# q, k and shift of the attention in two fp32r parts, with even and odd heads in opposite row halves of TensorE

## The chip, the core and the metric

One core of one Trainium2 chip runs the kernel. The metric is the device time of one execution in microseconds; a time is the median of several runs.

## The reference

One layer with gated cross-attention and a gated mixture of experts, on x of 4 x 512 x 256 in fp32. Cut to what matters:

```python
xn = layernorm(x)                                   # B, N, C = 4, 512, 256
q, k, v = split(xn @ w_qkv.T)                       # 16 heads of 16
k, v = concat([extra_k, k]), concat([extra_v, v])   # 512 context keys ahead: 1024 keys
attn = softmax((q * D**-0.5) @ k.T) @ v
x = x + tanh(g_xattn) * (attn @ w_proj.T + b_proj)
xf = layernorm(x)
scores = softmax(xf @ router_w)                     # 8 experts, top 2, capacity 256 tokens each
for k in range(2):
    out += dispatch(xf, top_expert[k], w1, w2) * weight[k]   # gelu(xe @ w1) @ w2
x = x + tanh(g_ffn) * (out + bias)
```

## The kernel before

All five engines have their programs written out by hand, with semaphores between them. There are two phases: attention with the routing of each batch (the kernel's first two thirds), then the eight experts.

**Projections.** For each batch b, VectorE (DVE) normalises x into `xn`; TensorE (PE) transposes it, projects v (L1172, kept in `v_stash` for all batches), then q and k in four tiles of 128 rows (L1181). q and k are not exact enough in one bf16 number, so each is cut into three bf16 parts: ScalarE (ACT) writes the fp32 value and its high part (L709, L710) and q's middle part (L714), DVE subtracts (`cut_q` L868, `cut_k` L875 to L877), GpSimd (POOL) makes q's last part (L552) and does the same for the context's keys (L523 to L526). SyncE (SP) stores the parts to HBM (`q_parts`, `k_parts`; L325, L335) and loads them back group by group (`load_group`, L372 and L375). This trip gives the layout for the matmuls: six pairs of parts (`PAIRS`) stacked over 96 rows of `q6` and `k6`, so that one matmul with 96 rows adds the six products.

**Attention.** A group is one batch's four heads (16 groups). The softmax needs the maximum of each row of scores before it. `max_scores` (L1131) makes the scores of one head and 128 queries against 1024 keys in two matmuls, and DVE's `row_max` (L886) reduces them; that is one unit, 16 to a group. The 16 maxima of a group are transposed (L1146), negated by ACT (L679), cut in three bf16 parts by POOL (`cut_max`) and copied by SP (`shift_rows`, L355) into rows 96 to 98 of `q6`, where `k6` holds ones. So the 99 rows of the scores matmul (L1217: 128 keys by 512 queries, keys in the partitions) give scores less their maximum, and ACT's exp (L742) goes straight into `pexp`. The values matmul (L1231) takes `pexp` in fp32: four heads in four column quarters of PE, 32 columns each (16 values and ones for the sum), 512 queries.

**The order.** `steps_at(c)` lists what every engine does in step c of 256. A step has the scores of two heads for one tile of keys, and each pair of steps the values of the tile before. At odd steps come two maximum units, of the group 24 steps ahead (`LEAD`). Scores go into PSUM banks 4 and 5 and wait for the exp that frees them; maxima go in turn to banks 0 and 1 or 2 and 3; values accumulate in bank 6; bank 7 serves transposes and the routing of the batch before, whose steps are listed by `ROUTE_AT`. `UNITS_AFTER` puts the first 24 units between the projections of batches 2 and 3. The last 24 steps have no maximum units.

**Experts.** From about 560 us: for each expert, two layers in which every fp32 number is split in two fp32r parts, and three of the four products are made (L1362, L1374).

## Time and profile before

| | us |
|---|---|
| median of 3 runs | 760.73 |
| lowest and highest | 758.24, 762.64 |
| span of the profiled execution | 760.0 |
| PE, DVE, ACT, POOL busy in it | 664.7, 502.8, 442.6, 260.2 |
| first exp starts at | 101.48 |
| step 8 starts, step 232 starts | 121.85, 492.55 |

The profiled execution's own time is its span, 760.0 us, which lies between the runs. Busy is the union of an engine's instructions; matmuls are pipelined and their records overlap, so that PE's busy share says when it had work in it and not how fast that went. In the rows below, "x4" is a count, and a bracket at the end names the idle time before the instruction and what ended it. PEld is PE's weight load, which can run beside a matmul.

### The profile page before, as it was taken

Reading aid. Unit: us, or ns where it says so; the run is one execution under the profiler, and the core shown is the slowest. Engines: PE = TensorE matmul, PEld = TensorE weight load, DVE = VectorE, ACT = ScalarE, POOL = GpSimd, SP = SyncE. Lnnn points to the kernel's source line nnn. Section 1 sums busy time; section 2 is a strip of 40 time slices with the busy share of each in tenths; the row PEclk is TensorE's granted clock in tenths of the full one; section 3 lists DMA queues with packets and bytes.
Section 4 is the critical chain, followed back from the end, with each engine's and each line's share of the span. In section 5 each row is a group of like instructions: output and inputs, shape, how many; then the busy total and the mean of one; then the engine's idle time right before and its main releaser. Section 6 shows DMA issues by size and latency. Waiting matters only on the chain.

```text
span 760.0 us, 12556 instructions
## 1 busy us (share of the span) xinstructions
PE 664.7 (87%) x3756; PEld 345.4 (45%) x3756; DVE 502.8 (66%) x770; ACT 442.6 (58%) x790; POOL 260.2 (34%) x300
## 2 busy tenths in 40 slices
PE   0879659999998999999999999996259999999994
PEld 0544212333242223343233333222149988999893
DVE  7588687887878878878878778803424654445640
ACT  1444226777766767766677766686125675455750
POOL 5258760001111270120441020612235444665443
PEclk9989889999999999999999999999569999999998
DMA  8979927443224054403423400103061554454222
GB/s 218 308 139 278 237 83 226 63 64 64 36 30 64 24 124 63 63 17 46 91 78 42 63 1 1 58 26 111 15 214 21 149 160 102 113 150 126 48 24 28
DMA packets 59017, 71.58 MB, mean 94 GB/s; under 512 B 7947, under 2 KB 47988, under 8 KB 58976
## 3 DMA queue, kind: packets, MB, share of 16 engines
q1 hardware_dynamic: 52256, 61.50, 34.7%
q0 software_dynamic: 6720, 9.61, 6.4%
q8 instruction: 16, 0.26, 0.2%
q14 instruction: 25, 0.20, 0.1%
HBM read 47.51 MB, written 24.22 MB: 94 GB/s over the span
## 4 chain that ended last, share of the span: by engine, by line
PE 39%; issue 28%; DVE 13%; POOL 8%; DMA 4%; ACT 3%; SPq 3%; POOLq 0%; DVEq 0%; ACTq 0%
PE ps L1362 12%; PE ps L1374 11%; DVE mx L886 5%; PE ps L1231 4%; PE ps L1217 3%; PE ps L1131 3%; ACT pexp L742 2%; POOL slot_rows L618 2%; PE ps L1181 2%; DMA q<-neg_parts 1%; DVE qk L875 1%; POOL neg_parts L490 1%; DMA q_parts<-parts 1%; DMA ctxk<-ctx_kT 1%; DVE xn L854 1%
## 5 line engine op out<-in xcount | busy, mean ns | idle before, releaser
L886 DVE TENSOR_REDUCE mx<-ps 128x1 f32<-128x1024 f32 x256 | 300.9, 1219 | 69.4 <-PE ps L1131 67.9
L742 ACT ACTIVATE pexp<-ps 128x512 f32<-128x512 f32 x512 | 276.0, 596 | 97.8 <-PE ps L1217 93.1
L1217 PE MATMUL ps<-q,k 99*128 99x512 bf16 x512 | 160.3, 387 | 4.6 <-ACT pexp L742 2.7
L1131 PE MATMUL ps<-k,q 96*128 96x512 bf16 x512 | 136.7, 383 | 17.9 <-DVE mx L886 17.3
L1231 PE MATMUL ps<-pexp,v_ones 128*32 128x512 f32 x1024 | 138.9, 615 | 0.7 <-ACT pexp L742 0.6
L1217 PEld LDWEIGHTS ps<-q,k 99*128 99x128 bf16 x512 | 42.9, 98 | 138.9 <-ACT pexp L742 118.9
L793 ACT ACTIVATE hid<-ps 128x512 f32<-128x512 f32 x64 | 38.4, 599 | 90.4 <-PE ps L1362 84.0
L1131 PEld LDWEIGHTS ps<-k,q 96*128 96x128 bf16 x512 | 47.1, 98 | 89.8 <-DVE mx L886 35.9
L490 POOL TENSOR_TENSOR neg_parts<-neg_m,held_p 16x128 bf16<-16x128 f32 x32 | 12.4, 389 | 206.5 <-ACT neg_m L679 205.2
L478 POOL TENSOR_TENSOR held_p<-held_p 128x1 f32<-128x1 f32 x70 | 28.5, 408 | 137.6 <-ACT prj L679 70.8
L1094 DVE TENSOR_TENSOR hid_lo<-hid,hid_hi 128x512 fp32r<-128x512 f32 x64 | 44.2, 691 | 43.3 <-ACT hid_hi L795 43.3
L1374 PE MATMUL ps<-w_hi,hid_hi 128*128 128x256 f32 x256 | 72.5, 283 | 0.0
L1374 PE MATMUL ps<-w_hi,hid_lo 128*128 128x256 f32 x256 | 72.1, 281 | 0.0
L1374 PE MATMUL ps<-w_lo,hid_hi 128*128 128x256 f32 x256 | 71.9, 281 | 0.0
L584 POOL TENSOR_TENSOR w_lo<-w_raw,w_hi 128x1024 fp32r<-128x1024 f32 x16 | 38.3, 2413 | 83.9 <-ACT w_hi L687 83.9
L646 POOL DMA_INDIRECT out<-y_sb,tok_u x32 | 50.1, 1564 | 9.2 <-issue 9.2
L1362 PE MATMUL ps<-xeT_hi,w_hi 128*128 128x512 f32 x128 | 51.1, 399 | 0.6 <-DVE xeT_lo L1070 0.6
L1362 PE MATMUL ps<-xeT_hi,w_lo 128*128 128x512 f32 x128 | 50.9, 398 | 0.0
L1362 PE MATMUL ps<-xeT_lo,w_hi 128*128 128x512 f32 x128 | 50.9, 397 | 0.0
L1087 DVE TENSOR_SCALAR y_sb<-ps,xe 128x256 f32<-128x256 f32 x32 | 15.4, 482 | 51.2 <-PE ps L1374 51.2
L1374 PEld LDWEIGHTS ps<-w_lo,hid_hi 128*128 128x128 f32 x256 | 48.7, 190 | 0.0
L1374 PEld LDWEIGHTS ps<-w_hi,hid_lo 128*128 128x128 f32 x256 | 48.6, 190 | 0.0
(139 smaller groups left out, 773.2 us busy)
## 6 DMA issues: line engine op xcount, KB each, us to landing
w_raw<-w SPq DMA_DIRECT2D x16, 1024.0 KB, 7.3
k<-k_parts SPq DMA_DIRECT2D x96, 128.0 KB, 4.8
q<-q_parts SPq DMA_DIRECT2D x96, 64.0 KB, 4.3
slot_rows<-empty SPq DMA_DIRECT2D x4, 1036.0 KB, 10.8
xe<-slot_rows SPq DMA_DIRECT2D x7, 518.0 KB, 4.5
k_parts<-c_parts SPq DMA_DIRECT2D x12, 256.0 KB, 6.1
q_parts<-parts SPq DMA_DIRECT2D x12, 256.0 KB, 4.3
k_parts<-parts SPq DMA_DIRECT2D x12, 256.0 KB, 4.7
```

The costliest lines, as they stand in the source:

```text
L478: return pool.tensor_tensor(held_p[:, k:k + 1], held_p[:, 9:10], held_p[:, 9:10], ALU.mult)
L584: pool.tensor_tensor(lo, raw, hi, ALU.subtract).then_inc(w1_lo, 1)
L646: pool.indirect_dma_start(out=out, out_offset=bass.IndirectOffsetOnAxis(ap=tok_u[k][:, s:s + 1], axis=0), in_=y_sb[k][:, s, :], in_offset= ...
L742: act.activation(buf[:, 2 * pair + j, :], scores_bank(c, j), ACT.Exp).then_inc(exp_done, 1)
L793: act.activation(hid[:, f % 4, :], bank(2 + f % 4), ACT.Gelu_apprx_tanh).then_inc(h_out, 1)
L886: dve.reduce_max(mx[:, group % 2, j:j + 1], bank(2 * (u % 2), 2).rearrange("p a t -> p (a t)"), AX_X).then_inc(max_done, 1)
L1094: dve.tensor_tensor(hid_p[1][:, f, :], hid[:, f % 4, :], hid_p[0][:, f, :], ALU.subtract) \
L1131: mm = pe.matmul(bank(2 * (u % 2) + half), q6[0:KROWS, head, qt * P:(qt + 1) * P], k6[0:KROWS, head, half * 512:(half + 1) * 512], start=T ...
L1217: pe.matmul(scores_bank(c, j), k6[0:AROWS, head, kt * P:(kt + 1) * P], q6[0:AROWS, head, :], start=True, stop=True).then_inc(st_ready, 1)
L1231: mm = pe.matmul(bank(6)[j * 2 * D:(j + 1) * 2 * D, :], v_ones[:, n, g % G * HG + j, :], pexp[n % NP][:, j, :], start=(n == 0), stop=(n == ...
L1362: mm = pe.matmul(bank(2 + f % 4), w1_p[k][a][:, c, f * P:(f + 1) * P], xeT[b][:, c, :], start=(c, a, b) == terms[0], stop=(c, a, b) == ter ...
L1374: mm = pe.matmul(bank(6 + s % 2)[:, 0:C], hid_p[a][:, f, s * P:(s + 1) * P], w2_p[k][b][:, f, :], start=(f, a, b) == terms[0], stop=(f, a, ...
```

## The change

q, k and the shift are cut into two fp32r parts in place of three bf16 parts, so there are three pairs of parts (48 rows, and 50 with the shift) in place of six. With 64 rows a head takes half of PE's rows: even heads lie in rows 0 to 63 of `q6` and `k6`, odd heads in rows 64 to 127. A step's two scores matmuls are now two heads of one half, and its maximum unit (one per step, not two each second step) is of a head of the other half; they are issued in turn. Values are done for 256 queries in each step, not 512 every second step. In the projections q and k come before v, ACT normalises batches 1 to 3, POOL subtracts for batches 1 to 3 and DVE for batch 0 straight out of PSUM; the first loads are issued earlier, `fill_slots` later, and 16 and 8 units lie in the projections of batches 2 and 3. The diff, cut to its core:

```diff
-NPART = 3
-PAIRS = [(0, 0), (0, 1), (0, 2), (1, 0), (1, 1), (2, 0)]
+NPART = 2
+PAIRS = [(0, 0), (0, 1), (1, 0)]
 KROWS = len(PAIRS) * D
 AROWS = KROWS + NPART
+HALF = P // 2
+HP = H // 2
 EPS = 1e-5
 ROOT_SEED = 1597463007.0
 NEWTON = 3
...
-UNITS_AFTER = {B - 2: (2, 2, 2, 2, 2), B - 1: (2, 2, 2, 4, 4)}
+UNITS_AFTER = {B - 2: (3, 3, 3, 3, 2, 2), B - 1: (2, 2, 2, 2, 0, 0)}
 NP = 4
+def unit_at(u):
+    g, j = u // SLOTS_PER_GROUP % G, u % SLOTS_PER_GROUP
+    half, at = 1 - j % 2, j // 2
+    return half, g * HG // 2 + at // QT, at % QT, half * SLOTS_PER_GROUP // 2 + at
 def steps_at(c):
     s, p, g = c % SLOTS_PER_GROUP, c % PERIOD, c // SLOTS_PER_GROUP
     behind = 1 <= g <= NGROUP
-    late = int(c > STEPS - LEAD + 1)
-    if behind and s == 1 + late:
+    if behind and s == 2:
         yield "copy_out", g - 1
     if c < STEPS:
         yield "scores", c
-    if 2 <= c <= STEPS + 1 and s % 2 == late:
-        yield "values", (s // 2 - 1) % KT
-    if s % 2 and c + LEAD < STEPS:
-        yield "max", c + LEAD - 1
+    if c + LEAD < STEPS:
         yield "max", c + LEAD
+    if 2 <= c <= STEPS + 1:
+        yield ("values0", "values1")[c % 2], (s // 2 - 1) % KT
...
-        k6 = sb("k6", [P, H, NKEY], BF16, phase1)
-        q6 = sb("q6", [P, H, T], BF16, phase1)
+        k6 = sb("k6", [P, HP, NKEY], F32R, phase1)
+        q6 = sb("q6", [P, HP, T], F32R, phase1)
...
+                    for half in range(2):
+                        row = half * HALF + KROWS + i
+                        sp.dma_start(q6[row:row + 1, HG // 2 * g:HG // 2 * (g + 1), :].bitcast(F32)
+                                     .rearrange("o j (q t) -> o (j q) t", t=P),
+                                     neg_parts[half * 8:(half + 1) * 8, i, :].bitcast(F32)).then_inc(shift_in[g], 16)
...
+                cols = slice(HG // 2 * g, HG // 2 * (g + 1))
+                for half in range(2):
+                    for r, (pq, pk) in enumerate(PAIRS):
+                        row = half * HALF + r * D
+                        for six, dram, part in ((q6, q_dram, pq), (k6, k_dram, pk)):
+                            heads = dram[bass.ds(b, 1), part, HG * D * g:HG * D * (g + 1), :] \
+                                .rearrange("a (j p d) t -> p d (a j) t", p=2, d=D)
+                            sp.dma_start(six[row:row + D, cols, :].bitcast(F32), heads[half]).then_inc(qk_in[g], 16)
...
+            store_ctx(0)
+            store_qk(0)
+            load_ctxk(1)
+            wait_stored(0)
+            load_group(0, 0)
+            load_group(0, 1)
+            store_ctx(1)
             sp.dma_start(b_row[:, :], b_proj.broadcast_to([P, C])).then_inc(consts_in, 16)
             sp.dma_start(bias_row[:, :], bias.broadcast_to([P, C])).then_inc(consts_in, 16)
             sp.dma_start(w_p[:, :, :], w_projT.rearrange("(k p) n -> p k n", p=P)).then_inc(consts_in, 16)
             sp.wait_ge(empty_done, 1)
             sp.dma_start(w_r[:, :, 0:E], router_w.rearrange("(k p) n -> p k n", p=P)).then_inc(consts_in, 16)
-            sp.dma_start(v_stash[:, 0, :, :, :].rearrange("p b t c -> p (b t) c"),
-                         ctx_v.rearrange("b (t p) c -> p (b t) c", p=P)).then_inc(vctx_in, 16)
-            store_ctx(0)
-            fill_slots(0)
-            fill_slots(1)
-            store_qk(0)
-            wait_stored(0)
-            load_group(0, 0)
-            store_ctx(1)
+            load_ctxk(2)
             store_qk(1)
-            load_group(0, 1)
+            load_group(0, 2)
             store_ctx(2)
-            load_group(0, 2)
+            load_ctxk(3)
+            load_group(0, 3)
             store_qk(2)
-            load_group(0, 3)
             store_ctx(3)
             shifts.step()
             shift_rows(0)
             store_qk(3)
-            fill_slots(2)
-            fill_slots(3)
+            for piece in range(4):
+                fill_slots(piece)
...
+            def cut_qk(b, half):
+                at = slice(2 * half, 2 * half + 2)
+                pool.wait_ge(hi_done, b * 4 + 2 * half + 2)
+                pool.tensor_tensor(qk[:, at, :], qk[:, at, :], qk_hi[:, at, :].bitcast(F32), ALU.subtract) \
+                    .then_inc(lo_done[half], 1)
...
+            pool.wait_ge(xn_done, 1)
+            cut_ctx(0)
+            pool.memset(v_ones[:, :, :, D:2 * D], 1.0)
+            cut_ctx(1)
+            cut_qk(1, 0)
+            cut_qk(1, 1)
             pool.wait_ge(vctx_in, 16)
-            pool.wait_ge(qkv_out, 6 + 2)
+            pool.wait_ge(v_out, 2)
             for g in range(G):
                 set_v(0, g)
-            batch(B - 1)
-            last_part(B - 1)
-            pool.wait_ge(qkv_out, 6 * B + 2)
+            cut_ctx(2)
+            cut_qk(2, 0)
+            cut_qk(2, 1)
+            cut_ctx(3)
             turn.step()
             cut_max()
+            cut_qk(3, 0)
+            cut_qk(3, 1)
...
+            def normalise(b):
+                act.wait_ge(xnT_ready, 2 * b)
+                for t in range(QT):
+                    at = b * QT + t
+                    ins = act.activation(xn[:, t, :], x_sb[:, at, :], ACT.Identity, bias=shift0[:, at:at + 1],
+                                         scale=rstd[:, at:at + 1])
+                ins.then_inc(xn_done, 1)
+            def project(b):
                 for k in range(2):
                     act.wait_ge(xnT_ready, b * 2 + (k + 1))
                     act.activation(xnT[:, k, :], bank(6 + k), ACT.Copy).then_inc(xnT_done, 1)
+                    if b == B - 1 and k == 0:
+                        turn_max()
+                for m in range(4):
+                    if b and m % 2 == 0:
+                        act.wait_ge(parts_out[m // 2], b * (NPART * 16))
+                    act.wait_ge(qkv_ready, b * 6 + (m + 1))
+                    src, scale = bank(m if b == 0 else 4 + m % 2), D ** -0.5 if m < 2 else 1.0
+                    if b:
+                        act.activation(qk[:, m, :], src, ACT.Copy, scale=scale)
+                    act.activation(qk_hi[:, m, :], src, ACT.Copy, scale=scale).then_inc(hi_done, 1)
+                if b + 1 < B:
+                    if b == 0:
+                        act.wait_ge(norm_done, 1)
+                    normalise(b + 1)
                 for j in range(2):
...
+                    act.wait_ge(qkv_ready, b * 6 + (j + 5))
+                    act.activation(v_stash[:, 1, b, 2 * j:2 * j + 2, :].rearrange("p t c -> p (t c)"),
+                                   bank(6 + j), ACT.Copy).then_inc(v_out, 1)
...
+            def cut_first(half):
+                at = slice(2 * half, 2 * half + 2)
+                dve.wait_ge(hi_done, 2 * half + 2)
+                if half == 0:
+                    dve.scalar_tensor_tensor(out=qk[:, at, :], in0=bank(0, 2), scalar=D ** -0.5,
+                                             in1=qk_hi[:, at, :].bitcast(F32), op0=ALU.mult, op1=ALU.subtract) \
+                        .then_inc(lo_done[0], 1)
+                else:
+                    dve.tensor_tensor(qk[:, at, :], bank(2, 2), qk_hi[:, at, :].bitcast(F32), ALU.subtract) \
+                        .then_inc(lo_done[1], 1)
...
+            def max_scores(u, i, at):
+                half, col, qt, _ = unit_at(u)
+                rows = slice(half * HALF, half * HALF + KROWS)
+                if at == 0:
+                    g = u // SLOTS_PER_GROUP
+                    if u % SLOTS_PER_GROUP == 0:
+                        pe.wait_ge(qk_in[g % G], (i + (g // G + 1)) * (4 * 16 * len(PAIRS)))
+                    if u >= 2:
+                        pe.wait_ge(max_done, unit.at(-1))
+                mm = pe.matmul(bank(2 * (u % 2) + at), q6[rows, col, qt * P:(qt + 1) * P],
+                               k6[rows, col, at * 512:(at + 1) * 512], start=True, stop=True)
+                if at == 1:
+                    mm.then_inc(s_ready, 1)
+                    unit.step()
...
+            def project(b):
                 def units(point):
-                    if counts:
-                        for _ in range(counts[point]):
-                            max_scores(unit.n)
+                    for _ in range(UNITS_AFTER[b][point] if b in UNITS_AFTER else 0):
+                        for at in range(2):
+                            max_scores(unit.n, 0, at)
                 pe.wait_ge(xn_done, b + 1)
-                pe.wait_ge(qkv_out, b * 6 + 2)
+                if b:
+                    pe.wait_ge(v_out, 2 * b)
                 for k in range(2):
+                    if b == B - 1 and k == 1:
+                        turn_max(0, first=True)
+                        pe.wait_ge(misc_free, 1)
                     for t in range(QT):
                         mm = pe.transpose(bank(6 + k)[:, t * P:(t + 1) * P], xn[:, t, k * P:(k + 1) * P], ident[:, :])
                     mm.then_inc(xnT_ready, 1)
                 pe.wait_ge(xnT_done, b * 2 + 2)
+                for m in range(4):
+                    if b:
+                        pe.wait_ge(hi_done, b * 4 + m - 1)
+                    for k in range(2):
+                        mm = pe.matmul(bank(m if b == 0 else 4 + m % 2), w_qkv[:, k, m * P:(m + 1) * P], xnT[:, k, :],
+                                       start=(k == 0), stop=(k == 1))
+                    mm.then_inc(qkv_ready, 1)
+                    units(m)
                 for j in range(2):
                     for t in range(2):
                         for k in range(2):
                                            xnT[:, k, (2 * j + t) * P:(2 * j + t + 1) * P], w_qkv[:, k, 2 * C:3 * C],
                                            start=(k == 0), stop=(k == 1))
                     mm.then_inc(qkv_ready, 1)
...
+                    units(4 + j)
+            for b in range(B):
+                if b == B - 2:
+                    for half in range(2):
+                        pe.wait_ge(lo_done[half], 1)
                 project(b)
-            pe.wait_ge(k_ones, 16)
-            for b, counts in UNITS_AFTER.items():
-                project(b, counts)
-            pe.wait_ge(qkv_out, 6 * (B + 1))
+            pe.wait_ge(k_ones, 32)
+            pe.wait_ge(hi_done, 4 * B)
+            pe.wait_ge(v_out, 2 * B)
...
+                            rows = slice(pair * HALF, pair * HALF + AROWS)
                             if s == 0:
-                                pe.wait_ge(shift_in[g % G], (i + (g // G + 1)) * (16 * NPART))
+                                pe.wait_ge(shift_in[g % G], (i + (g // G + 1)) * (2 * 16 * NPART))
                             for j in range(2):
-                                head = g % G * HG + 2 * pair + j
+                                col = g % G * HG // 2 + j
                                 if c == STEPS - LEAD + 1 and j == 0:
                                     pe.wait_ge(max_done, STEPS)
                                     pe.wait_ge(exp_done, st.at(-3))
                                 elif 1 <= c <= STEPS - LEAD:
                                     pe.wait_ge(exp_done, st.at(-1))
-                                pe.matmul(scores_bank(c, j), k6[0:AROWS, head, kt * P:(kt + 1) * P], q6[0:AROWS, head, :],
+                                pe.matmul(scores_bank(c, j), k6[rows, col, kt * P:(kt + 1) * P], q6[rows, col, :],
                                           start=True, stop=True).then_inc(st_ready, 1)
                                 st.step()
-                        elif what == "values":
-                            g = (c - (3 if c > STEPS - LEAD else 1)) // SLOTS_PER_GROUP
-                            if n == 0:
-                                group.step()
-                                pe.wait_ge(v_set, group.at())
-                                if c >= SLOTS_PER_GROUP:
-                                    pe.wait_ge(o_copied, group.at(-1))
-                            pv.step()
-                            pe.wait_ge(exp_done, pv.at() * HG)
-                            for j in range(HG):
-                                mm = pe.matmul(bank(6)[j * 2 * D:(j + 1) * 2 * D, :],
-                                               v_ones[:, n, g % G * HG + j, :], pexp[n % NP][:, j, :],
-                                               start=(n == 0), stop=(n == KT - 1))
-                            mm.then_inc(pv_done, 1)
+                                if c + LEAD < STEPS:
+                                    max_scores(c + LEAD, i, j)
+                        elif what in ("values0", "values1"):
+                            g, half = (c - 2) // SLOTS_PER_GROUP, c % 2
+                            if half == 0:
+                                if n == 0:
+                                    group.step()
+                                    pe.wait_ge(v_set, group.at())
+                                    if c >= SLOTS_PER_GROUP:
+                                        pe.wait_ge(o_copied, group.at(-1))
+                                pv.step()
+                                pe.wait_ge(exp_done, pv.at() * HG)
+                            at = slice(half * T // 2, (half + 1) * T // 2)
+                            for hh in range(HG):
+                                slot = 2 * (hh % 2) + hh // 2
+                                mm = pe.matmul(bank(6)[hh * 2 * D:(hh + 1) * 2 * D, at],
+                                               v_ones[:, n, g % G * HG + hh, :], pexp[n % NP][:, slot, at],
+                                               start=(n == 0 and half == 0), stop=(n == KT - 1),
+                                               skip_group_check=True)
+                            if half == 1:
+                                mm.then_inc(pv_done, 1)
```

## Rows read from the trace of the kernel before

**Rows 1.** The page's busy tenths of PE, 40 slices of 19 us.

```profile
PE   0879659999998999999999999996259999999994
```

**Rows 2.** The page's groups: line, engine, tiles, forms, count | busy, mean ns | idle.

```profile
L886 DVE TENSOR_REDUCE mx<-ps 128x1 f32<-128x1024 f32 x256 | 300.9, 1219 | 69.4 <-PE ps L1131 67.9
L742 ACT ACTIVATE pexp<-ps 128x512 f32<-128x512 f32 x512 | 276.0, 596 | 97.8 <-PE ps L1217 93.1
...
L1131 PE MATMUL ps<-k,q 96*128 96x512 bf16 x512 | 136.7, 383 | 17.9 <-DVE mx L886 17.3
```

**Rows 3.** Stretches: length, busy us of PE, PEld, DVE, ACT, POOL, granted clock, DMA share, GB/s.

```profile
101.48:121.85 20.37, 13.57 (x57) 3.50 (x56) 16.91 (x12) 8.67 (x16) 6.22 (x1) 0.83 0.58 160
...
217.56:276.93 59.37, 55.41 (x333) 19.43 (x325) 48.70 (x95) 39.13 (x76) 18.12 (x26) 1.00 0.32 59
```

**Rows 4.** Stretches again, of the exps (L742) alone: length, ACT busy (count).

```profile
121.85:133.49 11.64, 8.67 (x16) 1.00 0.55 178
...
217.56:276.93 59.37, 34.68 (x64) 1.00 0.32 59
276.93:492.55 215.62, 138.81 (x256) 0.98 0.28 48
...
503.41:512.23 8.82, 8.10 (x18) 1.00 0.00 0
```

**Rows 5.** Timeline of two quiet steps: start us, us, instruction, count.

```profile
200.12 0.60 PE L1217 MATMUL ps<-q,k 99*128 99x512 bf16 x2
...
200.56 1.03 PE L1131 MATMUL ps<-k,q 96*128 96x512 bf16 x4
201.19 2.36 DVE L886 TENSOR_REDUCE mx<-ps 128x1 f32<-128x1024 f32 x2 [0.53 <-PE ps L1131]
...
201.42 0.65 PE L1217 MATMUL ps<-q,k 99*128 99x512 bf16 x2
201.68 0.10 PEld L1217 LDWEIGHTS ps<-q,k 99*128 99x128 bf16 x1 [0.37 <-ACT pexp L742]
201.84 1.08 ACT L742 ACTIVATE pexp<-ps 128x512 f32<-128x512 f32 x2 [0.21 <-PE ps L1217]
...
202.00 1.07 PE L1231 MATMUL ps<-pexp,v_ones 128*32 128x512 f32 x8
...
203.00 0.39 PE L1217 MATMUL ps<-q,k 99*128 99x512 bf16 x1
```

**Rows 6.** The same, a window at the second half of the values matmuls.

```profile
202.46 0.61 PE L1231 MATMUL ps<-pexp,v_ones 128*32 128x512 f32 x4
```

**Rows 7.** Timeline of fp32r matmuls in the experts, behind transposes.

```profile
621.42 0.19 PEld L1374 LDWEIGHTS ps<-w_hi,hid_hi 128*128 128x128 f32 x1
621.45 0.36 PE L1374 MATMUL ps<-w_hi,hid_hi 128*128 128x256 f32 x1
...
621.65 0.28 PE L1374 MATMUL ps<-w_lo,hid_hi 128*128 128x256 f32 x1
621.77 0.28 PE L1374 MATMUL ps<-w_hi,hid_lo 128*128 128x256 f32 x1
```

**Rows 8.** The chain of work up to 130 us: start us, us, what.

```profile
10.47 6.60 DVE xn L854 x4
...
19.84 6.54 PE ps L1172 x16
...
39.22 3.04 DVE parts L877
...
43.20 2.75 DMA k_parts<-parts
...
102.83 5.97 DVE qk L875
```

**Rows 9.** Timeline of DVE ahead of the projections.

```profile
24.84 1.38 DVE L892 TENSOR_SCALAR xn<-x_sb,meanvar,rstd 128x256 f32 x4 [0.53 <-DVE rstd L849]
...
34.61 2.27 DVE L875 TENSOR_TENSOR qk<-qk,parts 128x1024 f32<-128x1024 f32 x1 [2.41 <-ACT parts L710]
```

More of the change, by code:

```diff
@@ L917, in _ @@
             norms_of(range(QT, B * QT))
-            with dve.Fori(0, B - 2) as b:
-                link_n.begin(b, 2)
-                next_batch(b)
-                cut_q(b)
-                cut_k(b)
-                link_n.end(B - 2)
-            for b, counts in UNITS_AFTER.items():
-                if b + 1 < B:
-                    next_batch(b)
-                for point, count in enumerate(counts):
-                    for _ in range(count):
-                        row_max(unit.n)
-                    if point == 2:
-                        cut_q(b)
-                cut_k(b)
+            dve.scalar_tensor_tensor(out=shift0[:, QT:], in0=meanvar[:, QT:, 0], scalar=-1.0, in1=rstd[:, QT:],
+                                     op0=ALU.mult, op1=ALU.mult).then_inc(norm_done, 1)
+            for half in range(2):
+                cut_first(half)
+            for u in range(LEAD):
+                row_max(u)
             def wait_turn():
```

192 lines of the change are left out of this document (50 added, 142 removed).

## The prediction, before the changed kernel was run

> **What bounds the kernel now.** I read the busy tenths by slice first [rows 1]: PE is at 9 through most of the attention and again in the experts, but a busy PE is not a PE at its peak, so I went on to the stretches [rows 3]. The kernel has four: the projections with the first maxima (0 to 101.5 us, the first exp), 256 attention steps (101.5 to 521), a short routing chain and the experts (to 760). The change touches the first two; the experts, 239 us, keep every instruction, and I carry them over. Counting exps (two a step) gives the pace: 16 in 11.64 us is 1.455 us a step where a group is undisturbed, 64 in 59.37 us is 1.86 where the routing of the batch before is woven in, and 256 in 215.62 us is 1.68 over the rest with both kinds; the last 24 steps have no maxima, and 8 of them, whose 16 exps start in 8.82 us (the row counts one more at each edge), take 1.10 each [rows 4].
>
> Two undisturbed steps, instruction by instruction [rows 5]. A pair of scores begins at 200.12 (0.60 us for two of 0.39: the second starts 0.22 after the first), four maximum matmuls follow, then two scores, of which the second waits for an exp and loads at 201.68; values begin at 202.00 and the next score at 203.00. The reader is to see a ring here: exp ends (201.63: ACT idles 0.21 until 201.84), score (201.68), values (202.00), first score of the next step (203.00), 0.43 later its exp, and the second exp behind it. Its terms: 0.055 + 0.32 + 1.00 + 0.43 + 0.49 + 0.60 = 2.90, against 2.88 measured from score to score (200.12 to 203.00). PE is full too: 8 matmuls of 0.22, values 1.00, 0.1 of switching is 2.85. DVE has two maxima in those 2.88 (2.36 us for two of 1.22, so one every 1.14), ACT four exps at one every 0.49 [rows 2, 5]. So **PE's row, bent round by the exps, sets the pace**; DVE would allow 1.14 a step and ACT 0.98.
>
> The switches: score at 201.68 to values at 202.00 is 0.32, a plain follower comes after 0.22, so 0.10 goes between them. The second four of the eight values matmuls start at 202.46 [rows 6], so a pass of 512 columns is 0.45, then 0.43; from 202.46 to the score at 203.00 is 0.54, again 0.10 over.
>
> **The change part by part.** 1. *Maxima beside scores.* A score of step c uses one row half, the maximum unit of step c the other, issued s, m, s, m. No row of before shows two row halves; the nearest are the values, where four matmuls in different column quarters start within 0.02 us and take 0.62 us as one does [rows 5]. Bound: a maximum costs nothing beside its score, or the full 0.22 in line. I take nothing. The Trainium skill (TensorE: Matmul & The Clock Gate, Packing small matmuls) says that matmuls of different row groups run concurrently, with about 4 ns between starts, so by it also the lower end.
>
> 2. *Weight loads in fp32r.* Of the experts' matmuls, the first of L1374 has its load in the open: it takes 0.36 instead of 0.28 and starts late besides; the next ones come every 0.12 with the load hidden [rows 7]. So an exposed fp32r load costs about 0.10, against 0.01 for bf16 (0.39 at 203.00 behind a switch, against the 0.38 that L1131 takes in a row [rows 2, 5]). It is exposed wherever PE has waited or switched: twice in the ring. Columns pass at nearly the same speed: L1131 in bf16 follows every 0.22, and I take 0.23 for fp32r. Whether the two row halves load together or one after the other is open: 0 or 0.10 more. The Trainium skill (the same page, Weight-path perf modes) has fast weight load only for types that are not FP32, which the 0.19 us of an fp32r load against 0.10 in bf16 agrees with [rows 5, 7].
>
> 3. *Values in halves.* Each step now does 256 columns: 0.24 + 0.21 = 0.45, and both switches, 0.20, come every step and not every second. The Trainium skill (TensorEngine Tiling (Array Packing), Key Properties) says that a change of tiling mode drains the engine; that speaks against this part, and the 0.10 of each switch is what the trace shows of it.
>
> The ring becomes: exp end to load 0.055, load 0.10, score to values 0.33, values 0.45, switch 0.10, load 0.10, score to exp 0.43, second exp 0.49, its end 0.60. That is 2.65 and spans two steps, since each step starts such a ring: **1.33 a step**. PE's own row: 0.10 + 2 x 0.23 + 0.10 + 0.45 + 0.10 = 1.21; with the halves' loads one after the other the ring is 2.75 (1.37) and PE 1.31. DVE 1.14. I take 1.35, between the two: 0.105 less than 1.455. Over the 224 steps from 121.85 to 492.55 that is -23.5 us. I use the same gain where routing is woven in: there units wait for row maxima behind DVE's routing work (DVE is busy 48.7 of 59.4 us [rows 3]), and one unit a step waits no worse than two every second step.
>
> 4. *More switches.* Transposes, projections and ranks use the full array, which was also the scores' mode and is no longer: some 55 such points in the 14 groups, 0.10 each, on the ring: +5.5 us.
>
> 5. *The last 24 steps.* No maximum to hide, so only costs: PE's row is 1.21 against 1.10 measured now [rows 4]: 24 x 0.11 = +2.5.
>
> 6. *The projections.* Now the path goes [rows 8]: xn of batch 0 takes 6.60 us from 10.47 (it runs beside POOL's cut of the context; four of the same kind take 1.38 later [rows 9]); v first (6.54), then q and k; three DVE cuts, the last from 39.22 for 3.04; the last store lands 2.75 after 43.20; group loads go out from 46 to 51.5, and the first maximum is at 57. After: POOL waits for xn, so xn is ready near 10.4; transposes 2.0, an eviction 0.6, q and k at once, 16 passes of 0.43 or 7.0 in all, and 2.5 more for a slow start as v has it now: 22.5. DVE's norms of the other batches I leave where they end now, 24.3 (xn of batch 1 starts at 24.84 [rows 9]); two cuts out of PSUM at 1.2 (as one row maximum): 26.7. Four stores of 0.5 MB, the last given 4.3 against the 2.75 of a part of half the size: 31. Loads, 12 issues at 0.43 and landing: 39. That is some 16 us sooner, and by then PE is the path: batch 1 to 40, batch 2 with 16 units (4 x 1.72 + 3.7 of values' projection, 16 units at DVE's 1.14 partly beside it, and a wait for the second batch's stores): 67; the first group's maxima turned and stored by 74, under batch 3 with 8 units, 67 to 85. First exp about 86 instead of 101.5: -15.5. The first eight steps take 20.4 us now [rows 3] (a DVE cut of 5.97, beside POOL's addition of b_row, stands in front of the maxima; the same cut took 2.29 alone [rows 8]); that cut moves to POOL ahead of the addition, so 8 x 1.4 = 11.2: -9. Together -24.5, bounds -12 (the stores and loads, +1/3 in stored bytes, are late and PE waits) and -32. SP's queue: 4 shift stores a group for 3, the group loads still 12 issues, fill_slots moved behind all of it, where only the first scatter, 150 us later, needs it: nothing. POOL's shift cut loses two of four operations, hidden six steps ahead of its use: nothing.
>
> Sum: -23.5 + 5.5 + 2.5 - 24.5 = -40. The profiled execution is 760.0 us and the median of the runs 760.7, so they are one: **720 us**.
>
> **The rivals.** (a) *The row halves don't run side by side.* Then every maximum is in line: 0.10 + 4 x 0.23 + 0.10 + 0.45 + 0.10 = 1.67 a step, +0.215 x 224 = +48, and with +5.5 + 2.5 - 24.5 it is +31.5: 792 us, slower. It decides where a maximum costs over about 0.15 us beside its score. For it: nothing in the trace shows row halves. Against: the column quarters do it. (b) *Loads stay hidden* (pulled ahead of the wait, or halved with the rows): the ring loses 0.20, 1.225 a step, with DVE at 1.14 right behind: -0.23 x 224 = -51.5, in all -68: 692 us. Against: the load at 201.68 does wait for the exp. (c) *The early part pays little and the ring is long*: PE waits on stores in batches 2 and 3 as it does now for q's parts, -12, and 1.40 a step, -12; with +5.5 and +2.5: 744 us. (d) *The clock falls*: PE, less full, drops to 1.2 GHz in stretches; the 20 us from 101.48, PE busy two thirds, have 0.83 now [rows 3]. If a quarter of the steps ran at half clock, 0.9 us of matmul time in each doubles: +50, 770. The Trainium skill (TensorE: Matmul & The Clock Gate) ties the clock to PE's activity; PE stays about 0.9 busy here, as where it has 1.00 now, so I give it little.
>
> **How the numbers follow.** Forecast 0.50 (its own range 706 to 736), (a) 0.17, (b) 0.11, (c) 0.16, (d) 0.06. The range takes in all but (a): 690 to 772. A measurement here tells about 0.5% (4 us) from no change. Faster: forecast, (b), (c) but for a little that falls within 4 us: 0.75; slower: (a) and most of (d): 0.20; the same: 0.05.
>
> **What would show it.** A maximum matmul starting within 0.02 us of its score (or 0.10, with loads in a row), not 0.23; 1.32 to 1.37 us a step in quiet groups; 0.10 of exposed load behind each switch; ACT's idle time still released by scores; the first exp at 86 us; q and k stored by 31; the last 24 steps a little slower; the experts as before. It is wrong if the quiet pace is over 1.455, if DVE has no idle time left, or if the first exp comes after 95.

## The result, and the profile after

The changed kernel takes **786.5 us** in the median of 4 runs (783.4 to 789.4), against 759.7 (758.2 to 762.6) before: a ratio of 1.035 [1.032, 1.038], slower. The forecast was 720, its range ended at 772. The profiled execution has a span of 781.7 us, 21.7 over that of before. Medians below are of all runs, ratios only of the executions in the faster of two states, so that for one kernel the two can lie up to 1.5% apart.

The page's busy tenths of PE and the granted clock under them:

```profile
PE   4946897999999989999899999999239999999994
...
PEclk9986898799997789999958998599659999999998
```

PE is as full as before [rows 1]. The line below it is the one to read: nine of the 23 slices of the attention (the 6th to the 28th, 105 to 541 us) stand at 5 to 8. And the groups of the page that answer to [rows 2] (line, engine, tiles, forms, count | busy, mean ns | idle, releaser):

```profile
L883 DVE TENSOR_REDUCE mx<-ps 128x1 f32<-128x1024 f32 x256 | 310.9, 1224 | 132.9 <-PE ps L1105 129.0
L742 ACT ACTIVATE pexp<-ps 128x512 f32<-128x512 f32 x512 | 280.3, 595 | 110.9 <-PE ps L1193 101.2
L1193 PE MATMUL ps<-q,k 50*128 50x512 f32 x512 | 226.5, 504 | 12.4 <-issue 6.2
L1105 PE MATMUL ps<-k,q 48*128 48x512 f32 x512 | 214.4, 505 | 10.4 <-DVE mx L883 8.7
```

DVE waits 132.9 us and ACT 110.9, nearly all of it for PE: PE is still the bound. Now an undisturbed stretch, its exps counted as in [rows 4], and then two of its steps instruction by instruction as in [rows 5]:

```profile
193.47:204.35 10.88, 8.69 (x16) 1.00 0.02 4
```

```profile
198.49 0.18 PEld L1193 LDWEIGHTS ps<-q,k 50*128 50x128 f32 x1 [0.41 <-ACT pexp L742]
198.49 0.50 PE L1193 MATMUL ps<-q,k 50*128 50x512 f32 x1
198.50 0.18 PEld L1105 LDWEIGHTS ps<-k,q 48*128 48x128 f32 x1
198.50 0.50 PE L1105 MATMUL ps<-k,q 48*128 48x512 f32 x1
198.72 0.18 PEld L1193 LDWEIGHTS ps<-q,k 50*128 50x128 f32 x1
...
198.83 0.39 PE L1193 MATMUL ps<-q,k 50*128 50x512 f32 x1
198.84 0.39 PE L1105 MATMUL ps<-k,q 48*128 48x512 f32 x1
...
199.16 0.64 PE L1212 MATMUL ps<-pexp,v_ones 128*32 128x256 f32 x8
...
199.73 0.18 PEld L1193 LDWEIGHTS ps<-q,k 50*128 50x128 f32 x1 [0.41 <-ACT pexp L742]
```

Score and maximum start together (198.83 and 198.84), so the row halves do run side by side. The second pair's loads begin at 198.72, and its matmuls 0.11 later: the load is in the open, and a pair takes 0.34 where I had counted 0.23 for the columns. Eight steps in 10.88 us are **1.36 us a step** (1.455 before). The heart of the change works as forecast. The time went into three other places: PE's clock, gaps of PE, and the part before the first exp.

**The clock.** Stretches of the attention (length, busy us of PE, PEld, DVE, ACT, POOL, granted clock, DMA share, GB/s):

```profile
129.40:146.50 17.10, 15.70 (x88) 5.62 (x88) 8.43 (x9) 7.91 (x15) 0.00 (x0) 0.50 0.33 50
146.50:235.20 88.70, 87.26 (x748) 36.51 (x740) 75.58 (x83) 68.55 (x129) 9.63 (x18) 1.00 0.31 47
286.40:388.80 102.40, 96.70 (x831) 41.33 (x830) 86.04 (x128) 74.70 (x141) 22.53 (x34) 1.00 0.37 62
388.80:416.10 27.30, 27.30 (x155) 8.67 (x153) 15.42 (x13) 14.76 (x28) 1.98 (x4) 0.50 0.33 53
```

Six stretches of the steps run at 1.2 GHz: 17.1 us from 129.4, 10.2 from 235.2, 10.2 from 259.1, 6.8 from 279.6, 27.3 from 388.8 and 23.9 from 484.4, together 95.5 us. Before had three, 13.6 us in all. The eight steps from 131.7 take 16.9 us, 2.1 a step, and run at half but for their last 2 us. Three of the six stretches begin in or just behind a gap of PE of 3 us or more (129.4, 279.6, 388.8); ahead of the other three no gap is longer than 0.8 us.

**Gaps of PE.** One where the steps reach the second group, at the chain of waits (start, us, what), and one at the turn of PE's loop (the branch's count and duration in ns, min/median/max, of the changed kernel; then PE's timeline):

```profile
121.16 0.04 issue
121.20 0.64 SPq L350
121.84 0.04 issue
121.88 8.88 DMA q<-neg_parts
130.76 0.04 issue
130.81 0.79 PE ps L1193
```

```profile
L295 PEldq COMPARE_BRANCH  x3: 83/3815/3928, 277.4 to 506.2; - x3
```

```profile
277.71 0.64 PE L1212 MATMUL ps<-pexp,v_ones 128*32 128x256 f32 x8
281.52 0.79 PE L1193 MATMUL ps<-q,k 50*128 50x512 f32 x1 [3.17 <-issue]
```

The group's shift rows, a few KB, need 8.88 us to land, for the 4 MB of fill_slots and the first weights were issued from 103 us on and are still moving: PE is idle 4.50 us. And two of three backward branches of PE take 3.8 and 3.9 us, where before had 208 and 231 ns: PE is idle 3.17 and 3.06 us at the turns, against 1.29 and 0.96. No other engine's branch is long (40 to 67 ns); the queue that carries instructions moved 0.66 MB in 40 packets here and 0.26 MB in 16 before.

**The early part.** The first exp is at 105.0, not at 86 (before: 101.5). The chain there:

```profile
45.91 0.43 SPq L320
46.34 0.04 issue
46.38 8.84 DMA k_parts<-ctxk
...
55.24 0.37 SPq L314
55.60 0.04 issue
55.65 0.47 SPq L329
56.12 0.04 issue
56.16 5.79 DMA q_parts<-qk
...
61.97 0.60 ACT qk L708
62.57 0.50 ACT qk_hi L709
63.06 0.04 issue
63.11 1.22 PE ps L1151
```

SP's queue has batch 1's context stores (L320) behind 24 group loads; then the context of batch 2 (L314) waits for them, and behind that wait stand batch 1's q and k stores (L329), whose data POOL had finished at 43.5. PE waits 9.9 us until those stores have read the buffer `qk` and ACT may fill it again.

Where the 21.7 us come from, by the start of exps: +3.5 to the first exp, -9.7 in the first eight steps, +9.1 in the next sixteen (the 4.5 us gap and the clock), +6.6, +9.2 and +5.7 in the three stretches in which the clock is at half again (from steps 72, 168 and 216), -8 in all over the steps between them, most of which run at full clock, +4.9 in the last 24 steps, +0.4 behind them.

### The profile page after: what moved, and what is told of

Read it like the earlier page. It is cut to its first block, busy times and chain, and to the rows that moved or that the text cites. A ratio compares the mean times of both kernels' runs of the same rounds, so it can differ in the third digit from the quotient of the medians.

```text
span 781.7 us, 14433 instructions
## 1 busy us (share of the span) xinstructions
PE 688.3 (88%) x4780; PEld 382.6 (49%) x4780; DVE 472.5 (60%) x746; ACT 448.2 (57%) x794; POOL 233.8 (30%) x262
## 4 chain that ended last, share of the span: by engine, by line
PE 44%; issue 27%; DVE 8%; DMA 8%; POOL 6%; SPq 4%; ACT 2%; POOLq 0%; DVEq 0%; ACTq 0%
PE ps L1345 12%; PE ps L1357 11%; PE ps L1193 7%; PE ps L1212 6%; DMA q<-neg_parts 3%; DVE mx L883 2%; POOL slot_rows L611 2%; SPq L350 2%; PE ps L1151 2%; PE ps L1105 2%; SPq L373 1%; DMA x_sb<-x 1%; PE ps L1158 1%; DMA k_parts<-ctxk 1%; DMA k_parts<-qk 1%
## 5 line engine op out<-in xcount | busy, mean ns | idle before, releaser
L883 DVE TENSOR_REDUCE mx<-ps 128x1 f32<-128x1024 f32 x256 | 310.9, 1224 | 132.9 <-PE ps L1105 129.0
L742 ACT ACTIVATE pexp<-ps 128x512 f32<-128x512 f32 x512 | 280.3, 595 | 110.9 <-PE ps L1193 101.2
L1193 PE MATMUL ps<-q,k 50*128 50x512 f32 x512 | 226.5, 504 | 12.4 <-issue 6.2
L1105 PE MATMUL ps<-k,q 48*128 48x512 f32 x512 | 214.4, 505 | 10.4 <-DVE mx L883 8.7
L1212 PE MATMUL ps<-pexp,v_ones 128*32 128x256 f32 x2048 | 181.6, 430 | 2.2 <-ACT o_t L748 1.5
L1193 PEld LDWEIGHTS ps<-q,k 50*128 50x128 f32 x512 | 94.0, 202 | 137.8 <-ACT pexp L742 113.1
L1105 PEld LDWEIGHTS ps<-k,q 48*128 48x128 f32 x512 | 90.9, 205 | 29.3 <-DVE mx L883 20.7
L486 POOL TENSOR_TENSOR neg_parts<-neg_m,held_p 16x128 fp32r<-16x128 f32 x16 | 6.2, 389 | 276.8 <-ACT neg_m L671 276.8
L1212 PEld LDWEIGHTS ps<-pexp,v_ones 128*32 128x32 f32 x2048 | 42.2, 113 | 93.3 <-issue 85.7
L1067 DVE TENSOR_TENSOR hid_lo<-hid,hid_hi 128x512 fp32r<-128x512 f32 x64 | 44.2, 691 | 43.6 <-ACT hid_hi L795 43.6
L1151 PE MATMUL ps<-xnT,w_qkv 128*128 128x512 f32 x64 | 37.6, 731 | 13.0 <-ACT qk_hi L709 10.2
```

What stands on the lines that cost most here:

```text
L742: act.activation(buf[:, 2 * pair + j, :], scores_bank(c, j), ACT.Exp).then_inc(exp_done, 1)
L883: dve.reduce_max(mx[:, u // SLOTS_PER_GROUP % 2, at:at + 1], bank(2 * (u % 2), 2).rearrange("p a t -> p (a t)"), AX_X).then_inc(max_done, 1)
L1067: dve.tensor_tensor(hid_p[1][:, f, :], hid[:, f % 4, :], hid_p[0][:, f, :], ALU.subtract) \
L1105: mm = pe.matmul(bank(2 * (u % 2) + at), q6[rows, col, qt * P:(qt + 1) * P], k6[rows, col, at * 512:(at + 1) * 512], start=True, stop=True)
L1151: mm = pe.matmul(bank(m if b == 0 else 4 + m % 2), w_qkv[:, k, m * P:(m + 1) * P], xnT[:, k, :], start=(k == 0), stop=(k == 1))
L1193: pe.matmul(scores_bank(c, j), k6[rows, col, kt * P:(kt + 1) * P], q6[rows, col, :], start=True, stop=True).then_inc(st_ready, 1)
```

## The experiments

### Three gaps, one by one and together

**a1**: PE's loop written out instead of a backward branch.

```
 def run_steps(eng, steps, tallies, turn=TURN, unroll=False):
     steps(0, turn)
+    if unroll:
+        for i in range(B - 1):
+            steps(turn, turn + PERIOD, i)
+        steps(turn + PERIOD * (B - 1), STEPS + PERIOD)
+        return
```

> The changed kernel, with PE's program for the three passes of the loop over batches written out (the other engines keep their loops). In the trace of the changed kernel PE's branch at the end of a pass takes 3.8 to 3.9 us at 277.4 and 384.1 (0.2 in the kernel before), PE is idle 3.1 us each time, and the granted clock is at half from 279.6 for 6.8 us and from 388.8 for 27.3 us. Theory: the branch makes the idle time, the idle time makes the clock fall, and the emptier loop keeps it down. Then both stretches at half go: 2 x 3.1 us, and 34 us at half pace, in which about 0.35 of the time is lost (2.11 us a step against 1.36), 12 us: about 768 us against 786. Rival 1, the gaps cost only themselves and the clock falls for another reason (matmuls with half the rows): 780 us, with half clock in as many stretches. Rival 2, code written out has to be fetched too and PE waits for that along the way: no gain, 786 us.

**a2**: the slots filled by POOL, two pieces after each of the first two groups' shift rows have landed, and the first weights behind a group's loads.

```
-            for piece in range(4):
-                fill_slots(piece)
             wait_stored(B - 1)
-            load_weights(0, 0)
...
             sp.wait_ge(st_ready, 2 * STEPS)
+            load_weights(0, 0)
             load_weights(1, 1)
```

> The changed kernel, with the four fills of slot_rows (4 MB) issued by POOL behind the second and third group's shift rows, and the first expert's weights (2 MB) loaded behind the attention steps. In the changed kernel the shift rows of group 1 are issued by 122.5 us and land at 130.8, behind these 6 MB; PE idles 4.5 us for them, and the clock is at half from 129.4 for 17.1 us. Theory: rows land 1.7 us after issue as elsewhere, no idle time, clock stays: 4.5 + 17 x 0.35 = 10 us less, 776 us. Rival, only the gap counts and the clock falls anyway: 782 us. Rival, the fills delay the loads of the next batch instead: no gain.

**a3**: in SP's queue, store_ctx(1) and store_qk(1) ahead of the second group's loads, the constants later.

```
             load_group(0, 0)
-            load_group(0, 1)
             store_ctx(1)
+            store_qk(1)
+            load_ctxk(2)
+            load_group(0, 1)
```

> The changed kernel, with SP's queue in another order: the stores of q and k of batches 1 and 2 ahead of the loads of groups 1 and 2, group 3 loaded behind the first shift rows. In the changed kernel SP issues the stores of batch 1 at 55.7 us, though their second part is ready at 43.5, since a load of the context ahead of them waits for a store that lands at 55.2 behind 24 group loads; ACT may not overwrite q until they have landed (62.0) and PE idles 9.9 us. Theory: stores issued at about 44, landed by 49, PE's wait shrinks to 1 or 2 us, and the first exp comes at about 94 instead of 105: 775 us. Rival, the next item of the same queue (the stores of batch 2, or group 1's load for the 17th unit) takes its place: first exp over 101, 783 us.

**a4**: all three.

> The three edits together: PE's loop written out, fills and first weights later, stores first. Theory, the gaps and what the clock does behind them are nearly the whole loss: 18 + 10 + 11 us less than the changed kernel, about 747 us, under the 760 of the kernel before, and half clock in the attention steps only in the stretches with routing (235, 259, 484). Rival, the clock falls for lack of work in PE even without gaps: over 765 us, and the granted clock in the steps still below 0.93.

Measured: a1 779.3 us (ratio 1.022 [1.016, 1.029]), a2 784.9 (1.019 [1.011, 1.026]), a3 781.6 (1.025 [1.020, 1.031]), a4 771.3 in 12 runs from 758.8 to 786.0 (0.997 [0.994, 1.001]). Each does its own work: the turns idle 1.89 and 2.06 us in a1, the gap at the second group is gone in a2, the first exp is at 95.8 in a3. But a1, a2 and a4 are near the times of their rivals (780, 782, over 765), in which the clock falls anyway, and not of the theory, by which the gaps make it fall (768, 776, 747); a3 has the early exp of its theory and yet the time of its rival (783, not 775). Of a1, stretches:

```profile
108.50:139.20 30.70, 30.70 (x173) 9.96 (x169) 17.62 (x15) 15.72 (x30) 5.74 (x3) 0.50 0.73 192
...
279.10:299.60 20.50, 20.50 (x120) 6.58 (x118) 11.92 (x10) 11.34 (x21) 1.78 (x4) 0.50 0.42 58
```

It has 78.5 us at half in its steps, a2 109.3, a3 116.1, and the profiled a4 (span 776.8, one of its longer executions) 126.3. Of a4's gaps in the steps one of 2.59 us is left, and the others are under 0.8; here are 44.4 us at half with PE busy for 44.2, and ahead of them PE was idle in its steps for no more than 0.77 us at a time:

```profile
243.80:288.20 44.40, 44.21 (x245) 14.60 (x245) 26.28 (x31) 22.57 (x42) 15.06 (x20) 0.50 0.37 78
```

The shorter executions of a4 say the same. The mean granted clock of all 12 is 0.870 to 0.914, where before had 0.946 to 0.959 in its 13 beside them. In a4's shortest, a span of 757.0 us at 0.914, that makes 130 us at half over the whole kernel, against 62 to 82 in before (estimates: twice the missing share of the span, as only 0.50 and 1.00 occur here). So the gaps are real, some 17 us, and removing them brings the shorter executions of a4 level with before and its median to 9 us above it, but they are not why the clock stays down. What keeps it there once it has fallen?

### What keeps the clock down

**b1**: head and maximum of a step in the same row half, so that none run beside each other.

```
-    half, at = 1 - j % 2, j // 2
+    half, at = j % 2, j // 2
```

> The changed kernel, with a step's maximum unit in the same row half as its scores instead of the other one. Theory: matmuls of one row half go one after the other, and each has its fp32r weight load in the open, as the pairs show it (0.33 us from pair to pair, 0.23 of it for 512 columns): four of them take 1.33 where two pairs took 0.66, and a quiet step goes from 1.36 to 2.0 us; +0.65 x 224, about 930 us, DVE far from its bound. Rival, the load hides under the matmul before it, as in the experts: 4 x 0.23, a quiet step 1.67, about 850 us.

**b2**: the same fp32r tiles read as bf16 (every second half word), which leaves the low bits of each part out of the products.

```
-  pe.matmul(scores_bank(c, j), k6[rows, col, kt * P:(kt + 1) * P], q6[rows, col, :],
+  pe.matmul(scores_bank(c, j), high(k6[rows, col, kt * P:(kt + 1) * P]), high(q6[rows, col, :]),
```

> The changed kernel, with the scores and maxima reading the high 16 bits of each fp32r number as bf16 (every second bf16 element), so that the low bits of both parts are left out of the products; rows, columns, halves and order are the same. Theory: the open weight load is a matter of fp32r: it falls from 0.10 to 0.01, pairs follow at 0.23 instead of 0.33, and a quiet step takes 1.36 - 0.10 = 1.26 (two loads on a ring of two steps), near DVE's 1.14. Rival: in row halves a load waits for the matmul before it whatever the type; then pairs still follow at 0.25 to 0.33 and the step at 1.3 or more.

**b3**: whole values every second step, as before (all 512 queries at the even step, `at = slice(0, T)`, and none at the odd one).

> The changed kernel, with the values for all 512 queries at each even step, as before, instead of 256 in each step. It saves one pair of switches in two steps, 0.20 us of PE. Theory: the ring through the exps decides: exp end, load, score, values 0.90, score, exp, exp is 3.1 us for two steps with the values whole, so a quiet step takes 1.55 against 1.36, +0.19 x 224: about 825 us. Rival: PE's sum decides: 1.26 a step, about 765 us.

**b4**: the kernel *before* with the second matmul of each maximum unit from the 25th on left out (the maximum then misses half of the keys), so that PE has less to do.

```
-                for half in range(2):
+                for half in range(2 if u < LEAD else 1):
```

> The kernel before, in which each maximum unit from the 25th on makes only the first of its two matmuls (512 of 1024 keys; DVE still reduces both banks, one of them stale). Full rows, bf16, the old order: PE only has less to do. Theory: a PE that is less full does not get its clock back quickly behind an idle gap. Then the steps stay at 1.44 to 1.45 by the ring, and behind the gaps of the loop's turns (about 1 us) and elsewhere the clock is at half for much longer than the 3.4 us that it now lasts; 765 to 790 us though PE does less. Rival: long stretches at half belong to half rows or fp32r: then the clock is as before, and the time the same or a few us less, 750 to 760 us.

The quiet pace of b2 and b3 came out to the hundredth: 1.26 and 1.55 us a step. Of b2, eight steps of exps, and two pairs in a row:

```profile
187.75:197.87 10.12, 8.68 (x17) 1.00 0.02 4
```

```profile
190.00 0.40 PE L1197 MATMUL ps<-q,k 50*128 50x512 bf16 x1
190.24 0.38 PE L1197 MATMUL ps<-q,k 50*128 50x512 bf16 x1
```

Pairs follow at 0.24 and not at 0.34. b2 takes 742.7 us (0.971 [0.969, 0.973]). Its clock falls eight times in its steps, but each stretch at half lasts only 3.4 to 6.8 us, 44.4 us in all. b4 takes 752.1 (0.984 [0.983, 0.986]), with 3.4 and 10.2 us at half in its first steps and then twice 3.4, 20.5 in all: an emptier PE does not keep the clock down by itself. b3 takes 790.4 (two runs, 779.4 and 801.5), where 825 was expected, and b1 1035 (two runs, 1010 and 1060), where 930 was and its rival had 850. Stretches of b1, then of b3:

```profile
110.70:335.90 225.20, 224.84 (x889) 102.86 (x888) 89.84 (x80) 89.90 (x154) 10.89 (x15) 0.50 0.25 46
335.90:394.00 58.10, 56.84 (x416) 28.89 (x415) 46.00 (x92) 36.32 (x69) 18.02 (x24) 1.00 0.35 66
```

```profile
115.90:546.00 430.10, 368.83 (x2272) 137.18 (x2270) 316.96 (x448) 298.77 (x567) 77.00 (x111) 1.00 0.33 62
```

b1 is busy all the time and stays at 1.2 GHz for 225 us on end; b3 is busy 86% and stays at 2.4 for 430. **The busy row does not tell what the clock follows.** From b1 and b2 I made a second theory: fp32r, with its loads in the open, keeps the clock down, and row halves as such do not.

**c2** is b1 with the bf16 views of b2.

> Scores and maxima in bf16 views of the parts (as in the kernel before this one that does so, the low bits of each part left out), and head and maximum of a step in the same row half, so that none run beside each other. Theory: it is fp32r with its loads in the open that keeps TensorE at 1.2 GHz once it has fallen, and not the row halves. Then the clock recovers within some 7 us each time as with halves apart in bf16 (3.4 to 6.8 us), the quiet pace is 4 x 0.22 + 0.45 + 0.2 = 1.55 us a step, and the time about 742.7 + 224 x (1.55 - 1.26) = 808 us. Rival: one row half at a time keeps the clock down whatever the type, as in fp32r in one half (225.3 us in a row at half, 1007.9 us in all): stretches of over 50 us at half, and over 900 us.

```profile
133.80:307.90 174.10, 173.74 (x727) 42.40 (x724) 73.32 (x66) 73.54 (x127) 6.00 (x14) 0.50 0.18 26
```

It takes 996.4 us (958.8 to 1028.1): 174.1 us on end at half, in bf16. The second theory fell; one row half at a time keeps the clock down in either type, once it has fallen. It does not make it fall by itself: c2's steps up to 133.8 us run at full clock.

**b5** is the changed kernel with each half of the values made twice (`for again in range(2):` around the four matmuls).

> The changed kernel with every half of the values made twice over (sums and values both double, so the outputs stay), 0.45 us more of PE's work a step. Theory: PE's open fp32r loads hold the clock down, not an engine with too little to do: stretches of 10 us and more at half remain, at least 60 us in all, each of their steps at 2.7 us, and the time is about 786 + 224 x 0.45 = 887 us or more. Rival: a fuller PE keeps 2.4 GHz: under 20 us at half in all, quiet pace 1.36 + 0.4 = 1.76, about 786 + 224 x 0.40 - 40 = 836 us.

```profile
118.90:303.20 184.30, 179.51 (x2091) 80.79 (x2089) 134.89 (x170) 116.73 (x220) 24.48 (x38) 1.00 0.38 70
```

834.4 us, ratio 1.097 [1.091, 1.103], quiet pace 1.69, and three stretches of 6.8 us at half in its steps, 20.4 where the changed kernel has 95.5. The rival held: fp32r and the open loads are all still there, and work that uses all rows has been added. (b3 adds none, but has half as many changes between halves and whole array.) The added work costs more than the clock gives back.

### The repairs where the clock recovers

**c1** is b2 with the three repairs (the low bits left out likewise), **c3** is b3 with them.

> The bf16 views together with the three repairs of the gaps (PE's loop written out, the slots filled after the first groups' shifts and the first weights later, context and q, k of batch 1 stored ahead of the group loads). Low bits of each part are left out of the products. Theory: with a clock that recovers, the gaps cost what they are long, so their removal is kept: 742.7 - 9.5 (first exp) - 4.5 (step 16) - 2.6 (loop turns) = 726 us. Rival: as with fp32r, where the three repairs took 17 us of idle time away and gave 8 back: then 734 us or more, with new stretches at half.

> The changed kernel with whole values every second step, in fp32r, and the same three repairs. Theory: this order does not fall to 1.2 GHz in its steps (3.4 us in all without the repairs), so the repairs keep their worth: 779.4 - 9.5 - 4.5 - 1 = 764 us, quiet pace 1.55. Rival: the repairs give the same 8 back through the clock: 772.

Stretches of c1:

```profile
93.00:206.00 113.00, 107.63 (x1003) 33.12 (x1001) 101.12 (x107) 93.97 (x177) 22.76 (x25) 1.00 0.48 100
206.00:247.00 41.00, 36.61 (x341) 11.01 (x344) 36.13 (x68) 28.84 (x56) 13.50 (x18) 0.92 0.43 79
247.00:427.90 180.90, 167.70 (x1548) 53.60 (x1546) 158.32 (x238) 139.88 (x265) 32.44 (x53) 0.99 0.31 52
```

c1 takes **718.5 us** (726 expected), ratio 0.946 [0.939, 0.952]: some 20 us less than b2 (0.971 less 0.946 of 761), where the gaps were some 17 long, so none of it was given back. Its steps have 17.0 us at half, for 44.4 in b2. It is faster than both kernels, but as a measure of what PE's clock and its loads cost here, not in place of them, since its products are coarser. c3 takes 782.7 (1.029 [1.023, 1.035]), more than the 764 expected and than the 772 of its rival: its profiled execution gained 6 us of the 15, and has three new stretches at half, of 6.8, 10.2 and 10.2 us, each in a routing stretch or at a loop turn. With 30.6 us at half in its steps for 3.4 in b3, whole values keep the clock up only in part.

## Why the prediction was wrong, point by point

- *Part 1, maxima beside scores cost nothing*: right, 0.01 us between the starts. Rival (a), 792, is near in its time by luck and wrong in its mechanism; b1 shows what it would have been: 3.05 a step in its stretches at half, and not 1.67, since the clock goes with it.
- *Part 2, the open load 0.10, the two halves' loads together*: right in size (0.11; starts 0.01 apart), but I had it only where PE has waited or switched, and the second pair of a step has it without either. Rival (b) would have had the pace of b2: with the loads hidden a step takes 1.26, for which I had 1.225.
- *Part 3, the ring, 1.35 a step*: right, 1.36. DVE and ACT both still wait for PE.
- *Part 4, more switches*: groups in which maxima are turned take 1.42 a step for 1.36, and before they took 1.52 for 1.455, so that no extra cost shows there; the +5.5 was too much if anything.
- *Part 5, the last 24 steps*: **mis-sized**, +4.9 us where I had +2.5, all at full clock. By eights they take 1.52, 1.34 and 1.22 a step, and took 1.36, 1.10 and 0.98. PE's row of 1.21 has one open load in front of its two pairs, and the pairs come every 0.34: with the second load it is 1.32 (an estimate).
- *Part 6, the early part, "first exp about 86"*: **failed**, 19 us. I let the stores take 4.3 us; k's took 7.98 from 25.31 on. I counted 12 issues of loads at 0.43; 24 stand ahead of batch 1's stores. And I checked SP's queue for what each issue costs, not for whom it holds up: batch 1 "to 40" needed stores that went out at 55.65. a3 gets 9.2 of the 19 back. The second term, the first eight steps, came as forecast (10.6 us for 11.2).
- *"fill_slots moved behind all of it ... nothing"*: **failed**. Its 4 MB, just ahead of shift rows on which scores wait, cost a gap of 4.5 us, which a2 removes.
- *The loop turn* is in no part: **missed**, 2 x 2 us. The branch goes with how much code PE's loop holds. b3, with half of the values matmuls in it, is back at 0.2 us and 16 packets of instructions; b5, with twice as many, takes 4.4 and 5.0 us and 54 packets (the branch in b3, then in b5):

```profile
L295 PEldq COMPARE_BRANCH  x3: 76/213/247, 281.0 to 499.6; - x3
L295 PEldq COMPARE_BRANCH  x3: 83/4448/4997, 299.1 to 552.2; - x3
```

Writing PE's loop out (a1) takes 1.3 and 1.0 us back. What is left there is a wait for ACT's exp, and ACT, whose loop was kept, stands idle for 2.36 us at the first of these turns, waiting for nothing that the profile shows.
- *Rival (d), the clock, given 0.06 because "PE stays about 0.9 busy here"*: **this is the step that decided**; the forecast itself has nothing for the clock in its sum. 95.5 us at half, 45 steps of 2.1 us, each 0.74 over 1.36: 34 us, and some 4 in before (both estimates). In the rival I had a quarter of the steps at 0.9 each, +50, half as much again, and gave it little for a reason that b1 and b3 refute: PE did stay over 0.9 busy, but the share of busy time does not say whether the clock holds. The Trainium skill (TensorE: Matmul & The Clock Gate, Part 1: The HAM clock gate) ties the clock to PE's activity; the runs agree only where activity is more than a busy row: b1 is busy 224.84 of 225.20 us and has 0.50.

In sum: -40 forecast, +19 for the first exp, +30 for the clock, +8.5 for the gaps (4.5, 1.9, 2.1), -0.7 in the first eight steps and +2.4 in the last 24 is +19 of the 21.7 measured. The other 2.5 are not placed; 2 of them lie in the 224 steps between, where gaps and clock can't be told apart, and 0.4 behind the steps. No experiment holds the clock up in the changed kernel as it stands, so the 30 us for the clock is worked out from the pace at either level and not measured by itself. The nearest check is b2: 0.10 a step over 224 steps is 22 us, its 51 us less at half are 18 by the same pace, and its span is 40.1 us shorter.

**Still open**: what exactly the clock follows, and what makes it fall where no long gap stands before. Shown is that one row half at a time holds it at half once it has fallen (b1, c2), that both halves in bf16 let it recover within 7 us (b2, c1), that added work over all rows does so too (b5), and that whole values with half the switches hardly let it fall (b3), though more so with the gaps closed (c3). Whether in b2 and c1 it is the hidden load or the type itself was not tried apart. Nor was, in b3 and b5, the longer unbroken run of values against the fewer switches in a microsecond.

## What to carry to other kernels

Packing two matmuls into opposite row halves does give their time back, but read the granted clock as a term of the sum: a stretch whose work no longer covers the array can stay at 1.2 GHz for tens of microseconds, behind a gap of 3 us and more as well as behind none over 0.8. So find out first whether the clock recovers. Where it did (b2 to c1), closing the gaps gave their full length; where it did not (a4), 126 us of the profiled steps were still at half. Count on the pace of hidden weight loads only once they are hidden (here 1.36 against 1.26 a step). And when DMAs are put in another order, list for each small transfer what large one now stands ahead of it, and for each wait in the queue who stands behind.

## What the runs showed of the hardware

- A pair of fp32r matmuls in opposite row halves has its weight loads in the open even when nothing is waited for: 0.34 us from pair to pair, against 0.24 for the same tiles read as bf16 (b2).
- One row half at a time at 1.2 GHz: up to 225 us on end in fp32r, 174 in bf16, with PE idle for less than 0.4 us of either. The clock comes back in each of the three stretches with routing, which have matmuls over the whole array among them, and is at half again 58 to 61 us later after the first two (b1, c2); the third leads into the last steps, and they run at full clock.
- PE's backward branch took 3.8 to 3.9 us twice in three turns in the changed kernel, 4.4 and 5.0 with more code in the loop (b5) and 0.2 with less (b3, and the kernel before).
- 12 runs of a4 lie between 758.8 and 786.0 us, and their mean granted clock falls from 0.914 in the shortest to 0.870 in the longest; 13 of the kernel before, beside them, lie between 759.6 and 765.3 us with 0.946 to 0.959.
